# Chunks of 1024 columns in place of 512 for a 8192 x 8192 adjacency product with layer norm, x spread anew per chunk

## The chip, the cores and the metric

The kernel runs on one core of a Trainium2 chip. The metric is the device time of one execution in microseconds. The kernel before was run three times: 748.31, 749.22 and 751.08 us. A fourth execution was profiled.

## What is computed

```python
keep = (u >= P_DROP).astype(x.dtype)          # P_DROP = 0.1
x_drop = x * keep / (1.0 - P_DROP)
h = x + jnp.matmul(adj, x_drop)
out = (h - mean(h, -1)) / sqrt(var(h, -1) + 1e-5)
```

`x`, `u` and `out` are 8192 x 64, `adj` is 8192 x 8192, all float32, so `adj` is 268.4 MB and the others 2.1 MB each.

## The kernel before

The contraction runs over the columns of `adj`, so `adj` must lie with its columns on the partitions. It is loaded as it is, and VectorE transposes it in blocks of 32 x 32.

**Tiling.** The 8192 rows are G = 4 groups of 2048, each 16 tiles of 128 rows. Within a group the columns come in C = 16 chunks of KC = 512. A chunk is loaded in two halves of 8 tiles, a half in UH = 4 transfers of 512 KB (a partition gets two neighbouring rows, 512 columns or 2048 B of each). `adj_in` is a ring of three halves (RING = 3). SyncE issues these loads in order (L136 to L149) and before the fourth and each later half waits until the half three back is turned.

**Turning.** Per half, VectorE issues two transposes of 2048 elements a partition (`turn_half`, L191; one for each e = k mod 2, read with a step of two elements), from `adj_in` to `adj_t`, which holds two whole chunks. Before it turns chunk c it waits until TensorE has used chunk c - 2.

**Contracting.** A block of 32 columns sits in each of the four 32-partition quarters, so TensorE works with matmuls of 32 partitions: for each of J = 16 blocks and each quarter r one matmul of 32 x 64 weights (rows of x) against 512 rows of `adj`, into `acc[r]`, with even and odd blocks in the two halves of 64 partitions (`contract`, L304). A float32 matmul is two records in the trace; so a chunk is 128 records. The weights of quarter r must lie on quarter r: `x_rep` holds the whole dropped x in four copies. It is filled once in group 0: eight times TensorE multiplies a piece of 512 columns by the selection matrix `sel` (`spread_step`, L291), and ScalarE copies four banks to `x_rep` (`copy_spread`, L156).

**x and u.** Both are loaded in the beginning in four pieces each, the first by ScalarE's queue, the others by POOL's, in runs of 512 B. `drop` (L185) makes the dropped x. `x_sb` keeps x for the residual.

**After a group.** ScalarE copies the four `acc` to `sums` (L164), TensorE adds the eight parts of a row and turns them back with `fold` (L338), and VectorE adds x (`add_residual`, L219), takes the statistics (L224 to L233) between turns of the next group's chunks 2 to 5, and POOL takes the root, normalises and stores (L373 to L391).

**The end.** The last half is turned transfer by transfer (`turn_last_half`), the last chunk contracted in two halves of columns (`contract_last`, L321), and then comes everything after a group for 2048 rows: copies by ScalarE and VectorE, 16 tiles folded, `finish_rows` for the two halves, two stores of 256 KB.

The order of all this is written out by hand in each engine's program, and semaphores join them.

Of the kernel before, what the change touches and what calls it, by code (L numbers as in the profile page):

```python
# [15 lines left out]
ALU = mybir.AluOpType  # L16
COPY = mybir.ActivationFunctionType.Copy

P = 128
# [6 lines left out]
def build(nc, x, adj, u, out):  # L26
# [6 lines left out]
    KC = 512  # L33
    C = N // KC
    BLOCKS = KC // (B * E)
    J = KC // B
    COLS = TILES * B
    W = N // (P * E)
    PIECES = 4
    WP = W // PIECES  # L40
    STEPS = C // 2
    WS = W // STEPS
# [5 lines left out]
    LAST = G * C * HALVES - 1  # L48
    assert COLS == 512 and E * D == P and WS * E * D == 512 and SPAN == 2 * 512

# [4 lines left out]

    x_v = x.rearrange("(w p e) d -> p w (e d)", p=P, e=E)
    u_v = u.rearrange("(w p e) d -> p w (e d)", p=P, e=E)
    out_v = out.rearrange("(w p e) d -> p w (e d)", p=P, e=E)

    with ExitStack() as ctx:  # L60
# [14 lines left out]
        x_drop = x_rep[:, W - WP:W, :, :].rearrange("p w q f -> p (w q f)")  # L75
        sel = sb("sel", [P, P])
        fold = sb("fold", [P, D])
        sums = sb("sums", [P, TILES * P])
        h = sb("h", [P, SPAN])
# [10 lines left out]
        x_loaded = [sem(f"x_loaded{i}") for i in range(PIECES)]  # L90
# [3 lines left out]
        half_turned = sem("half_turned")  # L94
        chunk_used = sem("chunk_used")
# [10 lines left out]
        last_loaded = [sem(f"last_loaded{i}") for i in range(UH)]  # L106
        last_sums = [sem(f"last_sums{i}") for i in range(2)]
        last_rstd = sem("last_rstd")
        last_var = sem("last_var")
# [5 lines left out]
        def copy_last_sums(copy, q, b):  # L115
            rows = slice(b * TH, (b + 1) * TH)
            return copy(sums[:, :].rearrange("f (n q r) -> f q n r", q=Q, r=B)[:, q, rows],  # L117
                        acc[q][:, :].rearrange("f (n r) -> f n r", r=B)[:, rows])

        block = ctx.enter_context(nc.Block())  # L120

        def load_x(eng, i):
            cols = slice(i * WP * E * D, (i + 1) * WP * E * D)
            part = slice(i * WP, (i + 1) * WP)
            eng.dma_start(x_sb[:, cols].rearrange("p (w f) -> p w f", f=E * D), x_v[:, part, :]).then_inc(x_loaded[i], 16)
            eng.dma_start(x_drop[:, cols].rearrange("p (w f) -> p w f", f=E * D), u_v[:, part, :]).then_inc(x_loaded[i], 16)

        def store_last(eng, b):
            eng.wait_ge(last_rows[b], TH)
# [3 lines left out]
            eng.wait_ge(last_stored[b], 16)  # L133

        @block.sync
        def _(sp):  # L136
            def load_half(g, c, i):
                n = (g * C + c) * HALVES + i
                if n >= RING:
                    sp.wait_ge(half_turned, n - RING + 1)  # L140
                for v in range(UH):
                    dst = adj_in[:, (n % RING) * UH + v, :].rearrange("p (e k) -> p e k", e=E)
                    landed = last_loaded[v] if n == LAST else adj_loaded[n % RING]
                    sp.dma_start(dst, adj_v[g, i * UH + v, :, :, c * KC:(c + 1) * KC]).then_inc(landed, 16)  # L144

            for g in range(G):
                for c in range(C):
                    for i in range(HALVES):
                        load_half(g, c, i)  # L149
            store_last(sp, 1)  # L150

        @block.scalar
        def _(act):
            load_x(act, 0)

            def copy_spread(s):  # L156

                act.wait_ge(spread_ready, s + 1)
                for q in range(Q):
                    nc.scalar.activation(x_rep[:, s * WS:(s + 1) * WS, q, :],  # L160
                                         spread[q][:, :].rearrange("p (w f) -> p w f", f=E * D),
                                         COPY).then_inc(spread_copied, 1)

            def copy_sums(g):  # L164
                act.wait_ge(chunk_used, (g + 1) * C)
# [3 lines left out]

            for s in range(STEPS):  # L170
                copy_spread(s)
            copy_sums(0)
            for g in range(1, G - 1):
                act.wait_ge(agg_ready, 2 * g)
                copy_sums(g)
            act.wait_ge(agg_ready, 2 * (G - 1))
            act.wait_ge(chunk_used, G * C)
            for b in range(2):
                for q in range(2):
                    copy_last_sums(nc.scalar.copy, q, b).then_inc(last_sums[0], 1)  # L180
# [3 lines left out]
        def _(dve):  # L184
            def drop(i):  # L185
                cols = slice(i * WP * E * D, (i + 1) * WP * E * D)
                dve.wait_ge(x_loaded[i], 32)
                nc.vector.scalar_tensor_tensor(out=x_drop[:, cols], in0=x_drop[:, cols], scalar=P_DROP,  # L188
                                               in1=x_sb[:, cols], op0=ALU.is_ge, op1=ALU.mult).then_inc(x_dropped, 1)

            def turn_half(g, c, i):  # L191

                n = (g * C + c) * HALVES + i
                slot = n % RING
                dve.wait_ge(adj_loaded[slot], (n // RING + 1) * UH * 16)
                if i == 0 and n >= 2 * HALVES:
                    dve.wait_ge(chunk_used, g * C + c - 1)  # L197
                src = adj_in[:, slot * UH:(slot + 1) * UH, :].rearrange("p u (t k s e) -> p e (u t) k s", t=E, s=B, e=E)
                dst = adj_t[:, c % 2, :].rearrange("p (k e i n r) -> p i e n k r", e=E, i=HALVES, n=TILES // HALVES, r=B)[:, i]
                for e in range(E):  # L200
                    last = nc.vector.transpose(dst[:, e], src[:, e])  # L201
                last.then_inc(half_turned, 1)

            def turn_last_half():

                slot = LAST % RING
                for v in range(UH):
                    dve.wait_ge(last_loaded[v], 16)
                    src = adj_in[:, slot * UH + v, :].rearrange("p (t k s e) -> p e t k s", t=E, s=B, e=E)
                    dst = adj_t[:, (C - 1) % 2, :].rearrange("p (k e u t r) -> p u e t k r", e=E, u=UNITS, t=E, r=B)[:, UH + v]  # L210
                    for e in range(E):
                        last = nc.vector.transpose(dst[:, e], src[:, e])  # L212
                last.then_inc(half_turned, 1)

            def turn_chunk(g, c):
                for i in range(HALVES):
                    turn_half(g, c, i)

            def add_residual(g, b):  # L219
                nc.vector.scalar_tensor_tensor(out=h[:, b * 512:(b + 1) * 512], in0=agg[b][:, :], scalar=1.0 / (1.0 - P_DROP),  # L220
# [213 lines left out]
```

## Time and profile before

| | us |
|---|---|
| median of three runs | 749.22 |
| the profiled execution | 750.63 |
| its span | 748.6 |
| VectorE busy | 603.8 (81%) |
| TensorE busy | 552.2 (74%) |
| ScalarE busy | 25.2 (3%) |
| POOL busy | 34.9 (5%) |

Busy time is the sum of an engine's instructions in the span. The mean granted TensorE clock was 0.887 of full speed. The rows of the trace used below are the profiler's: each instruction has its line in the program, what it writes and reads, and, if it waited, who released it. DMA rows count packets, the bytes they carry, and the time they took as a share of 16 engines; since an engine may have two packets under way, shares can come to a little over 100%. Packets under 512 B in the middle of the kernel are the records that announce a landing. Numbers before an `x` or after it count instructions.

### The profile page before, as it was taken

How to read it: one execution, taken by the hardware profiler on the slowest of the kernel's cores; microseconds unless marked ns; L12 is line 12 of the kernel's file. 1: busy time of each engine (PE TensorE's matmuls, PEld its weight loads, DVE VectorE, ACT ScalarE, POOL GpSimd, SP SyncE). 2: the span in 40 equal slices, each digit the busy share in tenths (PEclk: the TensorE clock that was granted, in tenths of full speed). 3: DMA queues.
4: the chain of work that ended last, by engine and by line, in shares of the span. 5: the costliest groups of instructions: out<-in, count | busy, mean ns of one | idle time of the engine just before them, and what ended most of it. 6: DMA issues, size and time to landing. Idle time of an engine off the chain costs nothing.

```text
span 748.6 us, 18192 instructions
## 1 busy us (share of the span) xinstructions
PE 552.2 (74%) x8512; PEld 216.1 (29%) x8512; DVE 603.8 (81%) x427; ACT 25.2 (3%) x49; POOL 34.9 (5%) x36
## 2 busy tenths in 40 slices
PE   1269788687887766867888787687779787668784
PEld 0023222232333222322244232222224332223333
DVE  1588987888879987888878988788887997788875
ACT  1011100111000000000010000000000000000000
POOL 4000000000000300000000040000000040000001
PEclk9998989899989899889899988989899888999987
DMA  9999999999999999999999999999999999999951
GB/s 292 361 387 387 387 386 387 382 379 386 386 385 385 379 388 386 386 386 383 387 386 377 383 389 387 386 381 383 386 386 386 383 379 391 387 384 386 387 203 29
DMA packets 143770, 275.91 MB, mean 369 GB/s; under 512 B 8400, under 2 KB 11472, under 8 KB 143696
## 3 DMA queue, kind: packets, MB, share of 16 engines
q1 hardware_dynamic: 139792, 268.73, 97.9%
q0 software_dynamic: 1296, 4.72, 1.9%
q8 instruction: 66, 1.08, 0.6%
q10 hardware_dynamic: 2608, 1.31, 0.6%
q14 instruction: 8, 0.07, 0.0%
HBM read 272.63 MB, written 2.10 MB: 367 GB/s over the span
## 4 chain that ended last, share of the span: by engine, by line
DMA 56%; DVE 27%; SPq 11%; issue 4%; PE 3%; DVEq 0%
DMA adj_in<-adj 56%; DVE adj_t L201 25%; SPq L144 11%; PE acc L315 1%; PE acc L332 1%; DVE stats L226 1%; DVE mean_var L230 0%; DVE h L286 0%; PE spread L341 0%; DVE h L220 0%; DVE sums L117 0%; DVE var_eps L244 0%; DVEq L60 0%; DVEq L197 0%; DVE var_eps L233 0%
## 5 line engine op out<-in xcount | busy, mean ns | idle before, releaser
L201 DVE STREAM_TRANSPOSE adj_t<-adj_in 128x2048 f32<-128x2048 f32 x254 | 571.7, 2290 | 119.0 <-DMA adj_in<-adj 118.9
L315 PE MATMUL acc<-adj_t,x_rep 32*64 32x512 f32 x8064 | 520.5, 668 | 169.8 <-DVE adj_t L201 169.8
L315 PEld LDWEIGHTS acc<-adj_t,x_rep 32*64 32x64 f32 x8064 | 192.9, 149 | 493.2 <-issue 276.5
L375 POOL TENSOR_TENSOR rstd<-var_eps,neg_half 128x16 f32<-128x16 f32 x3 | 8.8, 2931 | 580.6 <-DVE var_eps L233 580.6
L160 ACT ACTIVATE x_rep<-spread 128x512 f32<-128x512 f32 x32 | 16.5, 602 | 157.9 <-PE spread L300 157.9
L300 PE MATMUL spread<-x_rep,sel 32*128 32x512 f32 x64 | 10.1, 702 | 15.5 <-DVE x_rep L188 15.5
L168 ACT ACTIVATE sums<-acc 128x512 f32<-128x512 f32 x12 | 6.2, 602 | 378.4 <-PE acc L315 378.4
L341 PEld LDWEIGHTS spread<-fold,sums 128*128 128x128 f32 x128 | 14.8, 192 | 6.3 <-issue 6.3
L341 PE MATMUL spread<-fold,sums 128*128 128x64 f32 x128 | 15.7, 277 | 1.0 <-DVE sums L117 1.0
L188 DVE SCALAR_TENSOR_TENSOR x_rep<-x_rep,x_sb 128x1024 f32<-128x1024 f32 x4 | 4.8, 1194 | 14.2 <-DMA x_rep<-u 14.2
L414 POOL TENSOR_TENSOR rstd<-var_eps,neg_half 128x8 f32<-128x8 f32 x2 | 3.3, 1650 | 124.7 <-DVE var_eps L244 124.7
L300 PEld LDWEIGHTS spread<-x_rep,sel 32*128 32x128 f32 x64 | 2.7, 198 | 21.2 <-DVE x_rep L188 15.5
L226 DVE BATCH_NORM_STATS2 stats<-h 128x6 f32<-128x64 f32 x64 | 8.5, 208 | 0.1
L117 DVE COPY sums<-acc 128x256 f32<-128x256 f32 x4 | 1.4, 418 | 7.0 <-PE acc L332 7.0
L332 PE MATMUL acc<-adj_t,x_rep 32*64 32x256 f32 x256 | 7.1, 374 | 0.0
L117 ACT COPY sums<-acc 128x256 f32<-128x256 f32 x4 | 1.2, 386 | 171.9 <-PE acc L332 171.9
L220 DVE SCALAR_TENSOR_TENSOR h<-spread,x_sb 128x512 f32<-128x512 f32 x8 | 5.1, 670 | 1.6 <-PE spread L341 1.6
L332 PEld LDWEIGHTS acc<-adj_t,x_rep 32*64 32x64 f32 x256 | 5.7, 131 | 1.7 <-issue 0.5
L384 POOL TENSOR_TENSOR h<-h,rstd 128x1024 f32<-128x1024 f32 x3 | 5.7, 1904 | 0.4
L380 POOL TENSOR_TENSOR h<-h,mean_var 128x1024 f32<-128x1024 f32 x3 | 5.7, 1907 | 0.0
L212 DVE STREAM_TRANSPOSE adj_t<-adj_in 128x512 f32<-128x512 f32 x8 | 4.8, 669 | 0.0
L230 DVE BATCH_NORM_AGGREGATE mean_var<-stats 128x2 f32<-128x6 f32 x64 | 4.7, 149 | 0.1
(17 smaller groups left out, 17.7 us busy)
## 6 DMA issues: line engine op xcount, KB each, us to landing
adj_in<-adj SPq DMA_DIRECT2D x512, 512.0 KB, 7.9
x_sb<-x POOLq DMA_DIRECT2D x3, 512.0 KB, 12.2
x_rep<-u POOLq DMA_DIRECT2D x3, 512.0 KB, 13.8
out<-h POOLq DMA_DIRECT2D x3, 512.0 KB, 7.3
x_sb<-x ACTq DMA_DIRECT2D x1, 512.0 KB, 5.2
x_rep<-u ACTq DMA_DIRECT2D x1, 512.0 KB, 13.0
out<-h ACTq DMA_DIRECT2D x1, 256.0 KB, 2.3
out<-h SPq DMA_DIRECT2D x1, 256.0 KB, 2.3
```

Source lines behind the costliest of these rows:

```text
L144: sp.dma_start(dst, adj_v[g, i * UH + v, :, :, c * KC:(c + 1) * KC]).then_inc(landed, 16)
L160: nc.scalar.activation(x_rep[:, s * WS:(s + 1) * WS, q, :], spread[q][:, :].rearrange("p (w f) -> p w f", f=E * D), COPY).then_inc(spread_ ...
L168: nc.scalar.activation(dst, acc[q][:, :].rearrange("f (n r) -> f n r", r=B), COPY).then_inc(sums_copied, 1)
L201: last = nc.vector.transpose(dst[:, e], src[:, e])
L226: nc.vector.bn_stats(out=stats[:, n, :], in_=h[:, n * D:(n + 1) * D]).then_inc(stats_ready, 1)
L300: last = nc.tensor.matmul(spread[q][:, :], sel[part, :], x_drop[part, s * 512:(s + 1) * 512], start=True, stop=True)
L315: last = nc.tensor.matmul(acc[r][half * D:(half + 1) * D, :], x_rep[part, c * (W // C) + w, q, half * D:(half + 1) * D], adj_t[part, c % 2 ...
L332: last = nc.tensor.matmul(acc[r][half * D:(half + 1) * D, cols], x_rep[part, c * (W // C) + w, q, half * D:(half + 1) * D], adj_t[part, c ...
L341: last = nc.tensor.matmul(agg[b][:, n * D:(n + 1) * D], sums[:, tile * P:(tile + 1) * P], fold[:, :], start=True, stop=True)
L375: nc.gpsimd.tensor_tensor(rstd[:, :], var_eps[:, :], neg_half[:, :], ALU.pow).then_inc(rstd_ready, 1)
L380: nc.gpsimd.tensor_tensor(h_rows, h_rows, mean_var[:, :, 0:1].broadcast_to([P, TILES, D]), ALU.subtract).then_inc(centred, 1)
L384: nc.gpsimd.tensor_tensor(h_rows, h_rows, rstd[:, :].rearrange("p (n d) -> p n d", d=1).broadcast_to([P, TILES, D]), ALU.mult).then_inc(ro ...
```

## The change

- KC is 1024: C = 8 chunks a group, 32 in all. A half is 4 transfers of 1 MB, each run 4096 B. The ring is still three halves, so twice the bytes.
- Column k of a chunk is k = 256 q + 8 s + e: partition s of a turned block, quarter buffer q, block e. A turn is one transpose of 2048 elements a partition for one quarter q and one half i, read with a step of eight elements. `adj_t` holds one chunk in four quarter buffers; turn (q, i) waits until TensorE has used quarter q of the chunk before.
- x and u are loaded chunk by chunk with runs of 2048 B (eight rows of 64 on a partition), x by way of `sums` as four stages; only the dropped x (`x_drop`) stays. `x_rep` holds two chunks, and TensorE and ScalarE spread x anew for each of the 32 chunks.
- The residual x is loaded to `h` before each group's end, by POOL's queue, after the store that empties `h`.
- The last chunk is turned and contracted by halves of the rows. The sums of the first half of all columns' rows are copied and folded while the second half comes; for the second half of the rows the sums up to the last chunk are folded early as well, and only those of the last chunk come after it. The normalising at the end is two instructions over 512 elements a half, on POOL for the first and VectorE for the second.

```diff
-    KC = 512
+    KC = 1024
...
-        adj_t = sb("adj_t", [P, 2, J * COLS])
-        x_sb = sb("x_sb", [P, W * E * D])
-        x_rep = sb("x_rep", [P, W, Q, E * D])
...
+        adj_t = sb("adj_t", [P, Q, KE * COLS])
+        x_drop = sb("x_drop", [P, C, PIECE])
+        x_rep = sb("x_rep", [P, 2, Q, PIECE])
...
+        TURN_ORDER = ((0, 0), (1, 0), (2, 0), (0, 1), (3, 0), (1, 1), (2, 1), (3, 1))
...
+        def load_x(eng, i):
+            eng.dma_start(x_in[:, i % STAGES, :], x_k[i]).then_inc(x_loaded[i], 16)
+            eng.dma_start(x_drop[:, i, :], u_k[i]).then_inc(x_loaded[i], 16)
...
             for g in range(G):
                 for c in range(C):
                     for i in range(HALVES):
-                        load_half(g, c, i)
+                        n = (g * C + c) * HALVES + i
+                        if n >= RING:
+                            m, half = divmod(n - RING, HALVES)
+                            sp.wait_ge(turned, turns(m, Q - 1, half))
+                        for v in range(UH):
+                            dst = adj_in[:, (n % RING) * UH + v, :].rearrange("p (e k) -> p e k", e=E)
+                            sp.dma_start(dst, adj_v[g, i * UH + v, :, :, c * KC:(c + 1) * KC]).then_inc(adj_loaded[n % RING], 16)
...
             def copy_spread(s):
                 act.wait_ge(spread_ready, s + 1)
+                if s >= 2:
+                    act.wait_ge(quarter_used, (s - 1) * Q)
                 for q in range(Q):
...
+            def turn(n, q, i):
+                m = n * HALVES + i
+                slot = m % RING
+                dve.wait_ge(adj_loaded[slot], (m // RING + 1) * UH * 16)
+                if n > 0:
+                    dve.wait_ge(quarter_used, (n - 1) * Q + q + 1)
+                src = adj_in[:, slot * UH:(slot + 1) * UH, :].rearrange("p u (t q s e) -> p q (u t) e s", t=E, q=Q, s=B, e=KE)
+                dst = adj_t[:, q, :].rearrange("p (e i n r) -> p i n e r", e=KE, i=HALVES, n=TH, r=B)
+                nc.vector.transpose(dst[:, i], src[:, q]).then_inc(turned, 1)
...
+            def chunk(g, c):
+                n = g * C + c
+                for turn_no, (q, i) in enumerate(TURN_ORDER):
+                    if turn_no == 3:
+                        if g == 0 and c + 1 < C:
+                            drop(c + 1)
+                        if g > 0 and c in (2, 3):
+                            row_stats(g - 1, c - 2)
+                        if g > 0 and c == 4:
+                            aggregate_stats(g - 1)
+                        if g > 0 and c == 5:
+                            add_eps(g - 1)
+                    if turn_no == 5 and g > 0 and c == 1:
+                        add_residual(g - 1)
+                    turn(n, q, i)
...
+            for g in range(G):
+                for c in range(C):
+                    n = g * C + c
+                    if n == LC:
+                        break
+                    contract(g, c, 0)
+                    contract(g, c, 1)
+                    if g > 0 and c == 1:
+                        pe.wait_ge(h_ready, 2 * g)
+                    spread_step(n + 1)
+                    contract(g, c, 2)
+                    contract(g, c, 3)
+                    if g > 0 and c == 0:
+                        fold_group(g - 1)
+            pe.wait_ge(spread_copied, CHUNKS * Q)
+            for q in range(Q):
+                contract_last(q, 0)
+            pe.wait_ge(sums_copied, G * Q)
...
+            def load_residual(g):
+                pool.dma_start(h[:, :].rearrange("p (w f) -> p w f", f=E * D),
+                               x_v[:, g * UNITS:(g + 1) * UNITS, :]).then_inc(h_loaded, 16)
...
             for g in range(G - 1):
                 normalise(g)
                 store(g)
+                pool.wait_ge(out_stored, (g + 1) * 16)
+                load_residual(g + 1)
```

How the instructions stand now. VectorE before, chunks 6 and 7 of group 0 (`chunk_used`: TensorE has used a whole chunk; `adj_loaded`: a half has landed):

```order
L201 STREAM_TRANSPOSE adj_t<-adj_in 128x8x8x32 [waits chunk_used,adj_loaded0]
L201 STREAM_TRANSPOSE adj_t<-adj_in 128x8x8x32
L201 STREAM_TRANSPOSE adj_t<-adj_in 128x8x8x32 [waits adj_loaded1]
L201 STREAM_TRANSPOSE adj_t<-adj_in 128x8x8x32
L201 STREAM_TRANSPOSE adj_t<-adj_in 128x8x8x32 [waits chunk_used,adj_loaded2]
L201 STREAM_TRANSPOSE adj_t<-adj_in 128x8x8x32
L201 STREAM_TRANSPOSE adj_t<-adj_in 128x8x8x32 [waits adj_loaded0]
L201 STREAM_TRANSPOSE adj_t<-adj_in 128x8x8x32
```

VectorE with the change, one chunk of 1024 of group 0 (the drop reads x from its stage in `sums`; `quarter_used`: TensorE has used one quarter of a chunk), and the first turns of the next:

```order
L215 STREAM_TRANSPOSE adj_t<-adj_in 128x8x8x32 [waits quarter_used,adj_loaded0] x3
L203 SCALAR_TENSOR_TENSOR x_drop<-x_drop,sums 128x512 [waits x_loaded7]
L215 STREAM_TRANSPOSE adj_t<-adj_in 128x8x8x32 [waits quarter_used,adj_loaded1]
L215 STREAM_TRANSPOSE adj_t<-adj_in 128x8x8x32 [waits quarter_used,adj_loaded0]
L215 STREAM_TRANSPOSE adj_t<-adj_in 128x8x8x32 [waits quarter_used,adj_loaded1] x3
L215 STREAM_TRANSPOSE adj_t<-adj_in 128x8x8x32 [waits quarter_used,adj_loaded2] x3
```

The 1024 columns are eight transposes in both. Before, the pairs follow the landings one by one; now three turns of the first half stand ahead of the first of the second half, and the fifth turn, the last to read the first half, behind it.

TensorE before, two chunks of group 0 with one spread:

```order
L315 MATMUL acc<-adj_t,x_rep 64x512 [waits spread_copied,half_turned]
L315 MATMUL acc<-adj_t,x_rep 64x512 x63
L315 MATMUL acc<-adj_t,x_rep 64x512 [waits spread_copied,half_turned]
L315 MATMUL acc<-adj_t,x_rep 64x512 x63
L300 MATMUL spread<-x_rep,sel 128x512 [waits spread_copied,x_dropped]
L300 MATMUL spread<-x_rep,sel 128x512 x3
```

TensorE with the change, one chunk of group 0:

```order
L312 MATMUL acc<-adj_t,x_rep 64x512 [waits spread_copied,turned]
L312 MATMUL acc<-adj_t,x_rep 64x512 x31
L312 MATMUL acc<-adj_t,x_rep 64x512 [waits turned]
L312 MATMUL acc<-adj_t,x_rep 64x512 x31
L306 MATMUL spread<-x_drop,sel 128x512 [waits spread_copied,x_dropped]
L306 MATMUL spread<-x_drop,sel 128x512 x3
L312 MATMUL acc<-adj_t,x_rep 64x512 [waits turned]
L312 MATMUL acc<-adj_t,x_rep 64x512 x31
L312 MATMUL acc<-adj_t,x_rep 64x512 [waits turned]
L312 MATMUL acc<-adj_t,x_rep 64x512 x31
```

The matmuls of `acc` are 128 instructions for 1024 columns in both; they come in four pieces of 32 now, each with a wait for its turn, and a spread stands in each chunk, after the second piece.

TensorE before, from the last group's start to the end:

```order
L341 MATMUL spread<-fold,sums 128x64 x8
L315 MATMUL acc<-adj_t,x_rep 64x512 x64
L341 MATMUL spread<-fold,sums 128x64 x8
L315 MATMUL acc<-adj_t,x_rep 64x512 x832
L332 MATMUL acc<-adj_t,x_rep 64x256 x128
L341 MATMUL spread<-fold,sums 128x64 x16
```

And with the change (L372 and L380 are the folds for the second half of the rows):

```order
L306 MATMUL spread<-x_drop,sel 128x512 x4
L312 MATMUL acc<-adj_t,x_rep 64x512 x64
L312 MATMUL acc<-adj_t,x_rep 64x256 x128
L339 MATMUL spread<-fold,sums 128x64 x8
L372 MATMUL spread<-fold,sums 128x64 x8
L312 MATMUL acc<-adj_t,x_rep 64x256 x128
L380 MATMUL spread<-fold,x_drop 128x64 x8
```

The folds of the first half of the rows, and the early ones of the second, stand between the two halves of the last contraction.

## Rows read from the trace of the kernel before

**Rows 1.** The page: span, DMA's share and rate in 40 slices.
```profile
span 748.6 us, 18192 instructions
...
DMA  9999999999999999999999999999999999999951
GB/s 292 361 387 387 387 386 387 382 379 386 386 385 385 379 388 386 386 386 383 387 386 377 383 389 387 386 381 383 386 386 386 383 379 391 387 384 386 387 203 29
```

**Rows 2.** The page: the chain that ended last, by engine.
```profile
DMA 56%; DVE 27%; SPq 11%; issue 4%; PE 3%; DVEq 0%
```

**Rows 3.** The waits, whole span: us in total, times, longest.
```profile
PE acc L315 <- DVE adj_t L201: 169.8, 61, 15.6
...
DVE adj_t L201 <- DMA adj_in<-adj: 118.9, 113, 7.7
...
SPq L144 <- DVE adj_t L201: 352.7, 124, 4.1
```

**Rows 4.** Timeline (start, us, work) and one window (PEclk: granted clock).
```profile
342.24 7.13 PE L315 MATMUL acc<-adj_t,x_rep 32*64 32x512 f32 x128 [0.91 <-DVE adj_t L201]
...
343.10 4.51 DVE L201 STREAM_TRANSPOSE adj_t<-adj_in 128x2048 f32<-128x2048 f32 x2 [0.91 <-DMA adj_in<-adj]
...
348.43 4.51 DVE L201 STREAM_TRANSPOSE adj_t<-adj_in 128x2048 f32<-128x2048 f32 x2 [0.83 <-DMA adj_in<-adj]
352.99 0.24 PEld L315 LDWEIGHTS acc<-adj_t,x_rep 32*64 32x64 f32 x16 [4.50 <-DVE adj_t L201]
...
352.99:361.81 8.82, 8.82 (x128) 3.37 (x128) 7.10 (x4) 0.00 (x0) 0.00 (x0) 0.81 1.05 387
```

**Rows 5.** The page: groups, busy us, mean ns, idle before.
```profile
L201 DVE STREAM_TRANSPOSE adj_t<-adj_in 128x2048 f32<-128x2048 f32 x254 | 571.7, 2290 | 119.0 <-DMA adj_in<-adj 118.9
...
L160 ACT ACTIVATE x_rep<-spread 128x512 f32<-128x512 f32 x32 | 16.5, 602 | 157.9 <-PE spread L300 157.9
L300 PE MATMUL spread<-x_rep,sel 32*128 32x512 f32 x64 | 10.1, 702 | 15.5 <-DVE x_rep L188 15.5
```

**Rows 6.** DMA between 300 and 400 us: packets, MB, share.
```profile
DMA packets 19928, 38.55 MB, mean 386 GB/s; under 512 B 1173, under 2 KB 1173, under 8 KB 19918
...
q1 hardware_dynamic: 19918, 38.39, 104.5%
```

**Rows 7.** DMA between 2 and 4 us, ScalarE's queue.
```profile
q10 hardware_dynamic: 839, 0.43, 72.4%
```

**Rows 8.** The page: DMA of POOL's queue, whole span.
```profile
q0 software_dynamic: 1296, 4.72, 1.9%
```

**Rows 9.** Timeline, VectorE at the start.
```profile
16.39 4.51 DVE L201 STREAM_TRANSPOSE adj_t<-adj_in 128x2048 f32<-128x2048 f32 x2 [0.96 <-DMA adj_in<-adj]
```

**Rows 10.** DMA between 714 and 730 us, 40 slices.
```profile
GB/s 394 369 394 389 394 374 394 394 369 394 384 405 364 364 297 256 241 225 169 143 51 0 0 0 0 0 0 0 0 0 0 0 0 0 0 41 0 0 0 0
```

**Rows 11.** Timeline, the end.
```profile
726.68 7.09 PE L332 MATMUL acc<-adj_t,x_rep 32*64 32x256 f32 x256
...
733.95 1.20 ACT L117 COPY sums<-acc 128x256 f32<-128x256 f32 x4 [171.85 <-PE acc L332]
...
734.80 3.76 PE L341 MATMUL spread<-fold,sums 128*128 128x64 f32 x32 [1.03 <-DVE sums L117]
...
739.50 0.68 DVE L220 SCALAR_TENSOR_TENSOR h<-spread,x_sb 128x512 f32<-128x512 f32 x1
...
740.22 1.11 DVE L226 BATCH_NORM_STATS2 stats<-h 128x6 f32<-128x64 f32 x8
741.37 0.64 DVE L230 BATCH_NORM_AGGREGATE mean_var<-stats 128x2 f32<-128x6 f32 x8
...
742.30 1.64 POOL L414 TENSOR_TENSOR rstd<-var_eps,neg_half 128x8 f32<-128x8 f32 x1 [0.95 <-DVE var_eps L244]
...
745.87 0.40 SPq L131 DMA_DIRECT2D out<-h  x1
```

More of the change, by code:

```diff
@@ L185, in drop @@
             def drop(i):
-                cols = slice(i * WP * E * D, (i + 1) * WP * E * D)
                 dve.wait_ge(x_loaded[i], 32)
[L188 to L202, printed above, removed]
@@ new lines, in last_rows_part @@
+            def last_rows_part(b):
+                tiles = range(b * TH, (b + 1) * TH)
+                for k in range(b + 1):
+                    dve.wait_ge(last_agg, b + k + 1)
+                    size = TH // (b + 1)
+                    cols = slice((b * TH + k * size) * D, (b * TH + (k + 1) * size) * D)
+                    nc.vector.scalar_tensor_tensor(out=h[:, cols], in0=spread[b + k + b][:, 0:size * D], scalar=1.0 / (1.0 - P_DROP),
+                                                   in1=h[:, cols], op0=ALU.mult, op1=ALU.add).then_inc(last_h, 1)
+                for k in range(b + 1):
+                    dve.wait_ge(last_h, b + k + 1)
+                    size = TH // (b + 1)
+                    for n in range(b * TH + k * size, b * TH + (k + 1) * size):
+                        nc.vector.bn_stats(out=stats[:, n, :], in_=h[:, n * D:(n + 1) * D]).then_inc(last_stats, 1)
+                dve.wait_ge(last_stats, (b + 1) * TH)
+                for n in tiles:
+                    nc.vector.bn_aggr(out=mean_var[:, n, :], in_=stats[:, n, :]).then_inc(last_aggregated, 1)
+                dve.wait_ge(last_aggregated, (b + 1) * TH)
@@ L311, in contract @@
+            def contract(g, c, q):
+                n = g * C + c
+                pe.wait_ge(turned, turns(n, q, 1))
+                if q == 0:
+                    pe.wait_ge(spread_copied, (n + 1) * Q)
+                for e in range(KE):
                     for r in range(Q):
-                        if c == 0 and j == 0 and g > 0:
+                        if c == 0 and q == 0 and e == 0 and g > 0:
                             pe.wait_ge(sums_copied, (g - 1) * Q + r + 1)
-                        part = slice(r * B, (r + 1) * B)
@@ new lines, in fold_tiles, with fold_group @@
+            def fold_tiles(dst, src, tiles, start=True, stop=True):
+                for k, n in enumerate(tiles):
+                    last = nc.tensor.matmul(dst[:, k * D:(k + 1) * D], src[:, n * P:(n + 1) * P], fold[:, :], start=start, stop=stop)
+                return last
+            def fold_group(g):
+                pe.wait_ge(const_ready, 3)
+                pe.wait_ge(sums_copied, (g + 1) * Q)
+                pe.wait_ge(spread_copied, ((g + 1) * C + 2) * Q)
+                for b in range(2):
+                    fold_tiles(agg[b], sums, range(b * TH, (b + 1) * TH)).then_inc(agg_ready, 1)
@@ L408, in _ @@
                                     pattern=[[-1, D]], channel_multiplier=1).then_inc(const_ready, 1)
+            for i in range(STAGES, C):
+                pool.wait_ge(x_dropped, i - STAGES + 1)
+                load_x(pool, i)
+            load_residual(0)
             for g in range(G - 1):
```

324 lines of the change are left out of this document (135 added, 189 removed).

## The prediction

> **What bounds the kernel now.** I read the page from the top. Its forty slices [rows 1] are the first thing to see: the DMA engines stand at 9 in all but the last two, and from the third on move 377 to 391 GB/s, mostly 383 to 388. No other engine is near that. The chain [rows 2] gives DMA 56% and DVE 27%; one might read into that a kernel that is one quarter VectorE. The waits say otherwise [rows 3]: VectorE waits 113 times for a load of `adj`, TensorE waits for VectorE, and what SyncE waits for (352.7 us) is a buffer of a ring whose next load isn't due yet. The timeline of one stretch shows the beat [rows 4]: a pair of transposes of 4.51 us starts at 343.10 and the next at 348.43, each after 0.8 to 0.9 us of waiting for its half chunk. So 2.10 MB arrive every 5.4 us, and VectorE is done before the next lot is there. The whole is a stream of 268.4 MB of `adj` through 16 DMA engines; the time is that stream, what else the same engines must move, and a tail.
>
> **Term 1, the packets of `adj`: -34.0 us.** A chunk of 1024 columns makes each run in memory 4096 B in place of 2048 B. Loads from SyncE move one run per packet: in 100 us in the middle [rows 6] there are 19918 packets, 1173 of them under 512 B (landing records), so 18745 of 2048 B, which is the 38.39 MB. 16 engines that never rest spend 1600 us there: 85.4 us per thousand packets, 85.4 ns each. What a packet of 4096 B costs isn't in a row of this queue. I take it from a line through two sizes. In the window from 2 to 4 us ScalarE's queue brings nearly only packets of 512 B: 839 in 72.4% of 16 x 2 us, so 27.6 ns each [rows 7]. The slope is (85.4 - 27.6) / 1536 = 0.0376 ns per byte, the rest is 27.6 - 19.3 = 8.3 ns for a packet of any size, and 4096 B then take 154.2 + 8.3 = 162.5 ns. All of `adj` took 131072 x 85.4 / 16 = 699.6 us; it will take 65536 x 162.5 / 16 = 665.6 us. The bounds: 699.6 us if bytes alone count (gain nothing), and some 40 us of gain if the landing records, which halve too, and the rounding hide one or two more nanoseconds of fixed cost. I take 34.0, since only a fixed cost explains both rows.
>
> The Trainium skill weighs against the size of this (DMA: Bandwidth & Descriptors, section Why small descriptors are slow): it states a fixed overhead of about 3 cycles per packet, at the 850 MHz that page gives 3.5 ns. By that the term would be 65536 x 3.5 / 16 = -14.5 us and the time near 740 us. The rows show more than twice that overhead, and I go by them.
>
> **Term 2, the first loads of x and u: -2.1 us.** The first piece came through ScalarE's queue in 2048 packets of 512 B, 2048 x 27.6 / 16 = 3.5 us; now it is 256 packets of 2048 B, 1.4 us. The rest comes through POOL's queue, which packs runs into packets of 4096 B: its 4.72 MB are 1152 of them and 144 landing records in 1.9% of 16 x 748.6 us [rows 8], so at most 197.6 ns each. 3 MB were 768 x 197.6 / 16 = 9.5 us; 3.5 MB are 896 packets, now of two runs, each at most 2 x 85.4: 9.6 us.
>
> **Term 3, the residual: +6.3 us.** x is no longer kept, so `load_residual` brings 512 KB four times in runs of 512 B: 4 x 128 x 197.6 / 16. Nothing hides a byte of it, since the engines that carry it are the bound; below it goes to 5.5 us if the packets go at 2 x 85.4.
>
> **What is off the path.** *VectorE.* Transposes stay 256 of 2048 elements (the order of the instructions, above). At 2.26 us (4.51 for two [rows 4]) a chunk needs 8 x 2.26 = 18.0 us, against 2 x 10.3 = 20.6 us of new loading; the drops and the statistics go in where VectorE waits anyway, ahead of the first turn of the second half (0.6 to 1.5 us a chunk). The cover left is about 2 us a chunk. *TensorE.* A chunk is 2 x 7.13 = 14.3 us [rows 4] plus a spread of x, now in every chunk: 10.1 / 8 = 1.3 us [rows 5], 24 more of them, 30 us in all, hidden as long as 15.6 is under 20.6. *ScalarE.* 96 more copies of 16.5 / 32 = 0.52 us [rows 5], 2.1 us a chunk on an engine with little else; their new wait, for the chunk two back, is over by then. *POOL.* It now waits for its store before it loads the residual; behind that stands only the next group's root, 150 us later, and VectorE's add of the residual, which needs the load, comes in the next group's second chunk. TensorE's spread there waits for that add and has been waiting for the same chunk's turns anyway. *The ring.* Count from the landing of a chunk's first half, T. Three turns end at T+6.8, the fourth waits for the second half at T+10.3, the fifth ends at T+14.8 and frees the first buffer; the queue runs dry at T+20.6. That leaves 5.8 us in which SyncE issues four loads and their first bytes come. VectorE starts the next chunk at T+21.6, so it is 1 us late there and regains it at the fourth turn. *Quarter buffers.* With TensorE at full clock the third quarter is contracted by T+25.6 (3.6 us each and 1.3 us for the spread, from T+12.5, none before its last turn) and is wanted by VectorE at T+26.1; the fourth by T+29.2, wanted at T+33.2. So TensorE may be 0.5 us late without a wait, and 3 us before VectorE is late at its fourth turn; the ring then holds some 4 us more before a load waits.
>
> **Term 4, the end: +2 us.** Now the last bytes land near 722.2 [rows 10] and the span ends at 748.6, 26.4 us later. In the new one count from the last landing, D. The first half of the last chunk is turned by D-0.3, and its 4 x 1.77 us of matmuls (7.09 / 4 [rows 11]) start once the chunk before is done, D-1.7, so they end at D+5.4. Four copies (2.1 us), folds of 16 tiles (3.76 us) and then the second half's 7.1 us, turned long before (D+9.0), bring TensorE to D+18.4. Copies 1.3, folds of 8 tiles 1.9, add and statistics of what is left 1.7, root 1.65, one multiply over 512 elements 0.7, and from the store's issue to the end 2.7 us [rows 11]: D+28.4. Between 0 and +7, the latter with TensorE at its lower clock in that stretch.
>
> **Sum.** D moves by -34.0 - 2.1 + 6.3 = -29.8 us, the span by -27.8 us. The profiled execution ran 750.6 us with a span of 748.6, the median of the three runs is 749.2; against the median that gives **721.5 us**. What a measurement here can tell from no change is about 0.5%, 3.7 us.
>
> **Rivals.**
> *A, slower: bytes are the bound.* If memory gives 386 GB/s whatever the run length, term 1 is nothing, and the 2 MB of residual and the tail stand alone: -2.1 + 6.3 + 2 = +6, **755 us**. It decides once 4096 B take over 169.3 ns. For it: the even 386 in every slice, and POOL's 4096 B packets at up to 197.6 ns. Against: those are eight runs each, and 512 B at 27.6 ns are too dear for bytes alone. Chance 0.05. The same page of the Trainium skill (section Bandwidth) names a per-core HBM limit of about 358 GB/s that binds loads; the trace doesn't agree, as 386 GB/s flow.
> *B, a smaller fixed cost.* Short packets may be dear for a reason that long ones don't share. With half of the 8.3 ns, term 1 is -17: **739 us**. Chance 0.06.
> *C, slower: VectorE becomes the bound through its read step.* The transposes read every second element before, every eighth now, and no row shows a step of eight. From 2.57 us each (20.6 / 8) VectorE sets the pace, from about 2.7 us the kernel is slower than before (the first landing before 20 us, as it was before 16.39 with half the bytes [rows 9], 256 turns, 20 us of other work on VectorE, 18 us after the last turn). With twice the time per element it is 256 x 4.4 + 58, over **1150 us**. Against: with a step of two 2048 elements take 2290 ns, 1.1 ns each [rows 5], and the dense add of 512 takes 0.68 us, 1.3 ns each [rows 11], so a step by itself costs nothing. Chance 0.08. The Trainium skill (Vector Engine (DVE) Microarchitecture Reference, the access granule of adjacent pairs) has a port at full rate only on runs of two adjacent words, with 1.7 to 2.5 ns a column otherwise; by that a transpose would already take 3.5 us or more, and [rows 5] has 2.29.
> *D, one buffer per quarter is too little.* TensorE waited 3.62 us, and the chunk that then began at 352.99 took 8.82 us at a granted clock of 0.81, the one before 7.13 [rows 4]. In the new kernel it idles some 4 us a chunk in one piece, and the first quarters may run at the lower level. If it is late by more than the 7 us above, the loads wait. Half a microsecond lost per chunk is 16 us: **737 us**. Chance 0.05.
>
> **How the numbers follow.** The forecast has 0.76. Its own bounds are -6 (fixed cost) and -3 (tail, residual) below, +5 (tail) above; B and D reach 739, so 712 to 738 us holds the forecast and most of both; A and C are left out (0.13). Faster by over 0.5%: 0.76 + 0.06 + 0.05, less 0.02 for a D that costs twice as much and more: 0.85. Slower: A and most of C, 0.12. Same: 0.03.
>
> **What would show it.** In the new profile: over 402 GB/s in the middle slices and half the packets in the queue of `adj`, each recorded near 163 to 170 ns; turns still 2.2 to 2.3 us; VectorE's waits for `adj` at the fourth turn of a chunk, 2 to 3 us; no wait of VectorE for TensorE's quarters of more than a microsecond; the residual's four loads and a last landing near 692 us; a tail of 28 us. The prediction is wrong if the rate stays at 386 (A), if a turn takes over 2.5 us (C), or if the slices show gaps in DMA (D).

## The result, and the profile after

The changed kernel takes **1018.65 us** (median of 4 runs, 1017.21 to 1018.94), the kernel before 748.76 (4 runs). The ratio is 1.360, 95% interval 1.356 to 1.363: 270 us slower, where 27 us faster was forecast. The page of the changed kernel:

```profile
span 1016.7 us, 18936 instructions
...
DVE  1999999999999999999999999999999999999996
...
DMA  9978876667876668877777866679877768867720
GB/s 355 391 268 330 331 269 246 263 244 304 330 269 243 255 244 317 315 266 294 266 255 303 329 237 259 241 268 364 313 257 266 268 228 325 301 239 274 297 93 22
...
q1 hardware_dynamic: 70160, 268.71, 70.4%
...
L215 DVE STREAM_TRANSPOSE adj_t<-adj_in 128x2048 f32<-128x2048 f32 x256 | 964.0, 3833 | 12.8 <-DMA adj_in<-adj 12.8
L312 PE MATMUL acc<-adj_t,x_rep 32*64 32x512 f32 (+1 forms) x8448 | 539.9, 658 | 404.3 <-DVE adj_t L215 404.3
...
L171 ACT ACTIVATE x_rep<-spread 128x512 f32<-128x512 f32 x128 | 66.1, 604 | 879.2 <-PE spread L306 879.2
```

Answering [rows 1], DMA is no longer at 9: it moves 272 GB/s over the span and has gaps. VectorE stands at 9 in 38 of 40 slices, 986.4 us busy of 1016.7. The row of L215 says why: its transposes have the 2048 elements a partition of L201 in [rows 5], and there are 256 of them, but one takes 3833 ns in place of 2290. TensorE and ScalarE do what the prediction counted: 24 more spreads, and 128 copies of 66.1 / 128 = 0.52 us. The waits, to hold against [rows 3]:

```profile
PE acc L312 <- DVE adj_t L215: 404.3, 65, 26.3
...
DVE adj_t L215 <- DMA adj_in<-adj: 12.8, 1, 12.8
...
SPq L158 <- DVE adj_t L215: 747.9, 61, 17.0
```

VectorE's turns wait for a load of `adj` once, at the start (before it was 113 times), and never for TensorE. SyncE now waits 748 us for VectorE. The timeline of one chunk:

```profile
401.67 30.09 DVE L215 STREAM_TRANSPOSE adj_t<-adj_in 128x2048 f32<-128x2048 f32 x8
...
405.51 5.97 PE L312 MATMUL acc<-adj_t,x_rep 32*64 32x512 f32 x64 [11.75 <-DVE adj_t L215]
...
413.01 3.69 PE L312 MATMUL acc<-adj_t,x_rep 32*64 32x512 f32 x64 [1.53 <-DVE adj_t L215]
...
416.64 1.14 PE L306 MATMUL spread<-x_drop,sel 32*128 32x512 f32 x8
...
417.71 7.12 PE L312 MATMUL acc<-adj_t,x_rep 32*64 32x512 f32 x128
```

Eight transposes take 30.09 us back to back, 3.76 each, where 18.0 were counted against 20.6 us of loading. TensorE follows and is done with each quarter before VectorE needs its buffer again. The rate of the loads between 400 and 500 us, in slices of 2.5 us, stops and starts:

```profile
GB/s 362 18 0 0 167 380 415 415 333 308 411 424 416 100 0 0 203 367 401 403 347 403 413 406 410 398 36 7 151 382 410 419 342 285 410 421 418 125 0 7
```

In its fullest slices it is 400 to 424 GB/s, above the mean of 386 before, which fits term 1 (k8_stream_4k, below, measures it alone). VectorE's turns took the gain away and more: rival C.

### The profile page after: what moved, and what is told of

The parts are those of the page before. It is cut to its first block, busy times and chain, and to the rows that moved or that the text cites. A ratio compares the mean times of both kernels' runs of the same rounds, so it can differ in the third digit from the quotient of the medians.

```text
span 1016.7 us, 18936 instructions
## 1 busy us (share of the span) xinstructions
PE 592.4 (58%) x8848; PEld 225.2 (22%) x8848; DVE 986.4 (97%) x408; ACT 76.8 (8%) x149; POOL 43.1 (4%) x50
## 4 chain that ended last, share of the span: by engine, by line
DVE 61%; issue 30%; PE 6%; DMA 2%; POOL 0%; POOLq 0%; DVEq 0%; SPq 0%
DVE adj_t L215 59%; PE acc L312 5%; DMA adj_in<-adj 2%; DVE stats L228 1%; PE spread L339 1%; PE spread L306 0%; DVE x_drop L203 0%; DVE h L222 0%; DVE mean_var L233 0%; POOLq L60 0%; DVEq L212 0%; SPq L158 0%; POOL rstd L409 0%; DVE stats L267 0%; POOL h L442 0%
## 5 line engine op out<-in xcount | busy, mean ns | idle before, releaser
L215 DVE STREAM_TRANSPOSE adj_t<-adj_in 128x2048 f32<-128x2048 f32 x256 | 964.0, 3833 | 12.8 <-DMA adj_in<-adj 12.8
L312 PE MATMUL acc<-adj_t,x_rep 32*64 32x512 f32 (+1 forms) x8448 | 539.9, 658 | 404.3 <-DVE adj_t L215 404.3
L171 ACT ACTIVATE x_rep<-spread 128x512 f32<-128x512 f32 x128 | 66.1, 604 | 879.2 <-PE spread L306 879.2
L306 PE MATMUL spread<-x_drop,sel 32*128 32x512 f32 x256 | 37.4, 655 | 8.4 <-DVE x_drop L203 8.4
L306 PEld LDWEIGHTS spread<-x_drop,sel 32*128 32x128 f32 x256 | 10.2, 186 | 33.9 <-issue 25.5
L203 DVE SCALAR_TENSOR_TENSOR x_drop<-x_drop,sums 128x512 f32<-128x512 f32 x8 | 5.2, 651 | 7.6 <-DMA x_drop<-u 7.6
L142 POOL DMA_DIRECT2D sums<-x x7 | 4.0, 570 | 83.1 <-DVE x_drop L203 82.2
L387 POOL DMA_DIRECT2D h<-x x4 | 3.6, 896 | 14.8 <-DMA out<-h 14.8
L143 POOL DMA_DIRECT2D x_drop<-u x7 | 3.8, 538 | 0.0
L222 DVE SCALAR_TENSOR_TENSOR h<-spread,h 128x512 f32<-128x512 f32 x6 | 3.7, 650 | 0.0
L372 PE MATMUL spread<-fold,sums 128*128 128x64 f32 x16 | 3.6, 421 | 0.0
L372 PEld LDWEIGHTS spread<-fold,sums 128*128 128x128 f32 x16 | 3.5, 333 | 0.0
```

Of the source, the lines that this page charges most:

```text
L171: nc.scalar.activation(x_rep[:, s % 2, q, :], spread[q][:, :], COPY).then_inc(spread_copied, 1)
L203: nc.vector.scalar_tensor_tensor(out=x_drop[:, i, :], in0=x_drop[:, i, :], scalar=P_DROP, in1=x_in[:, i % STAGES, :], op0=ALU.is_ge, op1=A ...
L215: nc.vector.transpose(dst[:, i], src[:, q]).then_inc(turned, 1)
L306: last = nc.tensor.matmul(spread[q][:, :], sel[part, :], x_drop[part, s % C, :], start=True, stop=True)
L312: return nc.tensor.matmul(acc[r][half * D:(half + 1) * D, cols], x_rep[part, (g * C + c) % 2, q, e * D:(e + 1) * D], adj_t[part, q, e * CO ...
L372: nc.tensor.matmul(spread[2 + b][:, k * D:(k + 1) * D], sums[:, n * P:(n + 1) * P], fold[:, :], start=(k == 0), stop=False)
```

## The experiments

k2, k3, k8 and k9 were run once each, the others four or five times. Intervals are 95% and for the ratio to the kernel before on the same chip (749.1 to 749.6 us there). k4 to k7 and k10 are k1_step2 with one more edit, and their diffs are against it.

**k1_step2: only the read step undone.**

```diff
-    x_k = x.rearrange("(c p e) d -> c p (e d)", p=P, e=KE)
+    x_k = x.rearrange("(c w p e) d -> c p w (e d)", w=KE // E, p=P, e=E)
...
-                src = adj_in[:, slot * UH:(slot + 1) * UH, :].rearrange("p u (t q s e) -> p q (u t) e s", t=E, q=Q, s=B, e=KE)
+                src = adj_in[:, slot * UH:(slot + 1) * UH, :].rearrange("p u (t h k s e) -> p e h (u t) k s", t=E, h=2, s=B, e=E)
...
-                nc.vector.transpose(dst[:, i], src[:, q]).then_inc(turned, 1)
+                nc.vector.transpose(dst[:, i], src[:, q // 2, q % 2]).then_inc(turned, 1)
...
+                block = ((q % 2) * KE + e) // Q * E + q // 2
```

The last line gives each matmul the rows of x that belong to its block.

> The changed kernel with one thing undone: a turn reads every second element again (a quarter buffer holds eight blocks of one parity), so x and u come in runs of 512 B instead of 2048 B. Order and size of the writes, packets of 4096 B, quarter buffers and the end stay. Theory R (the read step of eight elements makes a transpose of 2048 elements 3.83 us long): turns of 2.25 to 2.3 us, and the time the prediction had for this case, 715 to 730 us. Rival W (the order of the writes to the quarter buffers, e inside n): turns still 3.8 us, about 1018 us. Rival T (traffic: larger packets written to SBUF, more readers, slow the transposes): turns still 3.8 us or near 3, over 850 us.

Measured: **738.48 us**, ratio 0.986 (0.983 to 0.990).

```profile
span 737.7 us, 18936 instructions
...
DMA  9999999999999999999999999999999999999901
GB/s 305 382 408 398 385 408 408 408 402 406 397 401 395 393 393 402 395 385 385 400 405 398 406 389 404 403 390 400 385 402 410 396 400 392 404 409 396 388 15 31
...
L215 DVE STREAM_TRANSPOSE adj_t<-adj_in 128x2048 f32<-128x2048 f32 x256 | 569.2, 2281 | 112.4 <-DMA adj_in<-adj 92.4
```

The turns are 2281 ns and DMA is at 9 again. The writes to the quarter buffers have the same order and size and the packets still carry 4096 B, so W falls, and T with it. The time is 280 us under the changed kernel's, although x and u in short runs take some 2 us back; 17 us to the forecast of 721.5 stay.

**k2_before_step8: only the read step done**, in the kernel before.

```diff
-                src = adj_in[:, slot * UH:(slot + 1) * UH, :].rearrange("p u (t k s e) -> p e (u t) k s", t=E, s=B, e=E)
+                src = adj_in[:, slot * UH:(slot + 1) * UH, :].rearrange("p u (t w s e) -> p w (u t) e s", t=E, s=B, e=8)
```

> The kernel before with one thing changed: its two transposes a half read every eighth element, eight blocks from 256 columns, instead of every second; the columns are permuted against x, so what is multiplied is not the right pairing. Packets stay 2048 B and the writes stay as they are. Theory R: the 254 full transposes take 3.8 us each and the time is about 254 x 3.83 + 45 = 1015 to 1030 us. Rivals W and T: transposes of 2.29 us and 749 us.

Measured: 1018.79 us. The read step alone, with nothing else of the change, gives the changed kernel's time.

```profile
L201 DVE STREAM_TRANSPOSE adj_t<-adj_in 128x2048 f32<-128x2048 f32 x254 | 955.4, 3846 | 5.2 <-DMA adj_in<-adj 5.1
```

**k3_steps: the price by itself.**

```diff
+                base = adj_in[:, 0:4, :]
+                return bass.AP(base.tensor, base.offset, [list(base.ap[0]), [512, 8], [mid, 8], [step, 32]])
...
+            for i in range(4):
+                again(nc.vector.transpose(land(i), view(8, 1)))
```

> The kernel before with a block behind its last store, when nothing else runs: transposes of 2048 elements with read steps 1 to 9, 12 and 16, four of each, and plain copies of VectorE and ScalarE with steps 1, 2 and 8. Theory R: step 2 takes 2.25 us and step 8 about 3.8 us on the quiet core as well. Rival T: both 2.25 us when quiet. By the Trainium skill's rule of adjacent pairs (Vector Engine (DVE) Microarchitecture Reference) every step but 1 would be slow, step 2 too, 3.5 us and more; the trace of before already has step 2 at 2.26 us, so I expect a cost that comes in somewhere between 2 and 8, and copies of VectorE that show the same. ScalarE: no expectation, 1.8 us or 3.

Measured, as groups of VectorE and ScalarE after the last store (columns as in [rows 5]). Transposes: L323 is step 1, L325 step 2, L327 step 3, L329 step 4, L337 step 8, L343 step 16. Copies: VectorE L349 step 2, L351 step 8; ScalarE L194 step 2, L197 step 8:

```profile
L197 ACT ACTIVATE adj_t<-adj_in 128x2048 f32<-128x2048 f32 x4 | 15.5, 3877 | 0.1
...
L337 DVE STREAM_TRANSPOSE adj_t<-adj_in 128x2048 f32<-128x2048 f32 x4 | 15.3, 3835 | 0.1
...
L329 DVE STREAM_TRANSPOSE adj_t<-adj_in 128x2048 f32<-128x2048 f32 x4 | 15.2, 3798 | 0.1
...
L343 DVE STREAM_TRANSPOSE adj_t<-adj_in 128x2048 f32<-128x2048 f32 x4 | 14.4, 3606 | 0.1
L327 DVE STREAM_TRANSPOSE adj_t<-adj_in 128x2048 f32<-128x2048 f32 x4 | 11.7, 2923 | 0.1
L325 DVE STREAM_TRANSPOSE adj_t<-adj_in 128x2048 f32<-128x2048 f32 x4 | 9.2, 2312 | 0.1
L323 DVE STREAM_TRANSPOSE adj_t<-adj_in 128x2048 f32<-128x2048 f32 x4 | 9.2, 2312 | 2.5 <-DMA out<-h 2.4
L194 ACT ACTIVATE adj_t<-adj_in 128x2048 f32<-128x2048 f32 x4 | 8.2, 2038 | 200.6 <-DVE adj_t L352 200.5
L351 DVE COPY adj_t<-adj_in 128x2048 f32<-128x2048 f32 x4 | 8.0, 2010 | 0.1
...
L349 DVE COPY adj_t<-adj_in 128x2048 f32<-128x2048 f32 x4 | 4.9, 1227 | 0.1
```

Steps 1 and 2 cost the same, 3 is between, and from 4 on a transpose takes 3.6 to 3.84 us (steps 5, 6, 7, 9 and 12: 3830, 3802, 3832, 3822, 3730 ns). A step of 8 whose runs all start on a multiple of 8 takes 3836 ns, so at this step it makes no difference where the runs start; why 3 lies between isn't shown. The other two readers pay too: from step 2 to step 8 VectorE's plain copy goes from 1.23 to 2.01 us, ScalarE's from 2.04 to 3.88 us. Nothing else ran, so T is out a second time.

**k5_no_residual: term 3 by itself.** The loads of the residual for groups 1 to 3 are taken out; where VectorE waited for such a load it now waits for the store before it.

```diff
                 pool.wait_ge(out_stored, (g + 1) * 16)
-                load_residual(g + 1)
```

> The kernel of k1_step2 without the residual's loads for groups 1 to 3 (1.5 MB in runs of 512 B; h then adds the normalised rows of the group before, so the output leaves out the residual). By term 3 of the prediction that is 3 x 128 x 197.6 / 16 = 4.7 us less. If the mix of POOL's packets with the stream costs more than its own bytes, as the dips to 254 to 300 GB/s at the stores and loads suggest, 6 to 10 us less; if they fit in idle moments of the engines, 0 to 3 us.

Measured: 731.20 us, ratio 0.976 (0.972 to 0.980), 7.3 us under k1_step2. By the medians three loads cost 7.3 us, where term 3 has 4.7. But the two ratios (0.972 to 0.980 here, 0.983 to 0.990 for k1_step2) leave that difference uncertain by some 4 us either way, so 4.7 isn't excluded.

**k4_half_first: another order of the turns.**

```diff
-        TURN_ORDER = ((0, 0), (1, 0), (2, 0), (0, 1), (3, 0), (1, 1), (2, 1), (3, 1))
+        TURN_ORDER = ((0, 0), (1, 0), (2, 0), (3, 0), (0, 1), (1, 1), (2, 1), (3, 1))
...
-                    if turn_no == 3:
+                    if turn_no == 4:
```

> The kernel of k1_step2 with the order of the turns changed: all four quarters of the first half, then all four of the second, so that the first half's buffer is free after the fourth turn and not behind the wait for the second half. In k1_step2 the rate of the loads is 408 GB/s in some stretches and 394 to 400 in others, 398 in the mean of 40 to 700 us, and engines stand idle just after the fifth turn. Theory L (the loads are issued too late, some of the 16 engines run dry): SyncE issues about 4 us earlier, the mean rate rises to 404 to 408 GB/s, the last load lands 8 to 12 us earlier, the time falls to 724 to 731 us. Rival M (4096 B packets are now and then slow in memory, whatever is queued): rate 398 GB/s still, 735 to 741 us. Rival P (TensorE's quarters now hold VectorE up, since the fourth quarter is wanted at once): waits of VectorE for TensorE of 1 to 3 us a chunk, time as in k1_step2 or above.

Measured: 770.25 us, ratio 1.028 (1.026 to 1.030): rival P. VectorE's turns wait 80 times for TensorE, 114.8 us in all or 3.6 us a chunk, where 1 to 3 were expected (k1_step2 has 19.9 us in all). Its timeline:

```profile
165.59 2.31 DVE L215 STREAM_TRANSPOSE adj_t<-adj_in 128x2048 f32<-128x2048 f32 x1 [2.36 <-PE acc L313]
169.02 2.31 DVE L215 STREAM_TRANSPOSE adj_t<-adj_in 128x2048 f32<-128x2048 f32 x1 [1.12 <-PE acc L313]
171.26 0.65 DVE L203 SCALAR_TENSOR_TENSOR x_drop<-x_drop,sums 128x512 f32<-128x512 f32 x1
171.83 11.07 DVE L215 STREAM_TRANSPOSE adj_t<-adj_in 128x2048 f32<-128x2048 f32 x5
...
191.96 15.62 DVE L215 STREAM_TRANSPOSE adj_t<-adj_in 128x2048 f32<-128x2048 f32 x7 [1.12 <-PE acc L313]
...
213.37 2.31 DVE L215 STREAM_TRANSPOSE adj_t<-adj_in 128x2048 f32<-128x2048 f32 x1 [1.12 <-PE acc L313]
```

The fourth quarter is wanted while TensorE is still at it. Two turns, the four contractions behind them and a spread now form a circle, from 191.96 to 213.37 us here: 21.4 us, longer than the 20.6 of a chunk's loading. This is rival D of the prediction. The order of the change avoids most of it, and not all: k1_step2 has 23 such waits, the longest of 1.8 us, where the prediction had none over a microsecond. What was lost to the circle and what to loads that were issued at other times isn't separated here, so this run doesn't decide between L and M.

**k6_spread_later: the circle made shorter.**

```diff
                     contract(g, c, 1)
+                    contract(g, c, 2)
                     if g > 0 and c == 1:
                         pe.wait_ge(h_ready, 2 * g)
                     spread_step(n + 1)
-                    contract(g, c, 2)
```

> The kernel of k1_step2 with TensorE's spread of the next chunk one piece later, behind the third quarter's contraction. Theory Q (the circle of turns and quarters is nearly as long as a chunk's loading: the turn of the second half of quarter 1, then three contractions and the spread, then the third quarter's next turn and the turn again): the circle is 1.1 us shorter, VectorE's waits for TensorE (19.9 us in k1_step2) go to under 5 us, the loads are issued earlier, and 3 to 10 us are won: 728 to 735 us. If the circle had slack everywhere (rival M, the memory itself), nothing: 736 to 741 us.

Measured: 737.38 us, ratio 0.985 (0.982 to 0.987). VectorE's waits for TensorE fell to 4.5 us as Q said, but the time only by 1.1 us, and the intervals overlap. Q's circle is real, and no gain from loosening it stands clear of the noise; the 3 to 10 us expected didn't come.

**k7_issue_later: lead taken away.**

```diff
-                            sp.wait_ge(turned, turns(m, Q - 1, half))
+                            sp.wait_ge(turned, turns(m, Q - 1, half) + 1 - half)
```

> The kernel of k1_step2 with SyncE waiting one turn more (2.3 us) before it loads into the buffer of a chunk's first half. Theory L (some DMA engines run dry before the next loads come): each chunk loses a part of the 2.3 us, 10 to 50 us in all, and the mean rate falls under 390 GB/s. Rival M (nothing runs dry, memory is slow at times): within 4 us of k1_step2.

Measured: 768.68 us, ratio 1.026 (1.023 to 1.028), 30 us more, or 0.94 us a chunk for 2.3 us less lead (the time between the issue of a load and the end of the loads queued before it). The mean rate between 40 and 690 us is 381 GB/s, 399 in k1_step2. Theory L holds, M doesn't.

**k10_free_early: lead given.** The fifth turn reads the other half's buffer, and SyncE waits for the third turn instead.

```diff
-                m = n * HALVES + i
+                m = n * HALVES + (1 if (q, i) == (3, 0) and n < LC else i)
...
-                            sp.wait_ge(turned, turns(m, Q - 1, half))
+                            sp.wait_ge(turned, turns(m, 2 if half == 0 and m < LC else 3, half))
```

> The kernel of k1_step2, in which the fifth turn of a chunk (fourth quarter, first half) reads the second half's buffer, which has landed by then, so that the first half's buffer is free after the third turn, 8 us earlier; lengths, order and waits between VectorE and TensorE stay. The fourth quarter's blocks of the first half hold the second half's rows, so that part of the product is wrong. Theory L: with 8 us more lead no DMA engine runs dry, the mean rate of 40 to 690 us goes from 399 to 404 to 408 GB/s, VectorE waits less at the fourth turn, and the time falls by 8 to 14 us, to 724 to 731 us. Rival M: 736 to 741 us as before.

Measured: 734.40 us, ratio 0.981 (0.979 to 0.983). The rate in 40 slices between 40 and 690 us, first k1_step2 (399 GB/s in the mean):

```profile
GB/s 408 396 382 408 407 408 403 408 402 398 398 405 390 389 399 404 387 387 382 401 402 404 400 408 381 409 402 390 394 393 402 400 407 394 398 393 400 410 407 387
```

And k10_free_early:

```profile
GB/s 408 396 382 408 409 408 408 409 408 408 407 409 408 407 408 408 408 400 403 406 408 403 390 404 409 408 403 401 399 399 406 409 388 381 411 409 409 398 401 403
```

The second is flatter and has a mean of 404, as L expected; the time fell by 4.1 us, not 8 to 14, and the two intervals just meet (0.983). The stream ends otherwise, too. From 690 us on, in slices of 0.4 us:

```profile
GB/s 307 205 225 195 205 205 215 225 184 225 205 195 174 154 92 51 41 0 0 0 0 0 0 0 0 41 0 0 0 0 0 0 0 0 41 0 0 0 0 0
```

Only half the rate is left, and the last bytes land at 696.8 us, 7 us before k1_step2's. So not all of the gain in the middle reaches the end: some of the engines seem to have finished, while others still had their share to bring.

**k8_stream_4k and k9_stream_2k: term 1 by itself.** The ring's wait is on its own landing, and everything behind it is left out:

```diff
-                            sp.wait_ge(turned, turns(m, Q - 1, half))
+                    sp.wait_ge(adj_loaded[n % RING], (n // RING) * UH * 16)
```

> Only the loads of adj with runs of 4096 B and a ring of three halves, each freed by its own landing, and one store of zeros; all arithmetic is left out. By the prediction's term 1 (162.5 ns a packet) 65536 x 162.5 / 16 = 666 us and some 12 us around it, 403 GB/s; by the records of k1_step2 (median 159 ns, 408 GB/s in its best stretches) 658 + 12 = 670 us. Rival M: dips as in k1_step2 and 398 GB/s, 674 + 12 = 686 us.

> The same with runs of 2048 B: 268.4 MB at 386 to 388 GB/s, 692 to 696 us and some 8 us around it. If it were the kernel before that held its stream back and not the packets, it would come near k8_stream_4k.

Measured: 671.24 and 711.30 us. DMA between 100 and 200 us, with runs of 4096 B:

```profile
DMA packets 10628, 40.98 MB, mean 410 GB/s; under 512 B 624, under 2 KB 624, under 8 KB 10627
...
q1 hardware_dynamic: 10627, 40.97, 102.7%
```

With 2048 B:

```profile
DMA packets 20067, 38.69 MB, mean 387 GB/s; under 512 B 1183, under 2 KB 1183, under 8 KB 20066
...
q1 hardware_dynamic: 20066, 38.68, 105.3%
```

410 against 387 GB/s. The difference of the two kernels is 40.1 us. In the rates of the middle it is 268.4 / 0.387 - 268.4 / 0.410 = 39 us. k9 is 9 us above the 702 expected: 16 us of its span of 709.5 lie outside 268.4 / 0.387, where 8 were allowed; k8, with 15 outside, came out as expected. The kernels differ in the size of a half as well (4 MB and 2 MB), but in both the rate is even, so neither lacks queued loads. A stream alone gets 410 GB/s steadily from 4096 B runs, so memory isn't slow at times of itself, as M had it.

## Why the prediction was wrong

**The step that failed** is in rival C: "so a step by itself costs nothing". It read the price of a step of eight off a step of two, which the trace had at full rate, and gave C 0.08. The two aren't on one line: k3 has 2312 ns at two and 3835 at eight. So the entry "At 2.26 us a chunk needs 8 x 2.26 = 18.0 us" was 30.1 us, above the 20.6 of the loads, and the cover was gone. C itself was right as a mechanism. Its price was too high, since 4.4 us a turn was taken for what is 3.77; with 964.0 / 256 = 3.77 in its own sum, 256 x 3.77 + 58 = 1023 us, against a span of 1016.7. Its points of decision (2.57 and 2.7 us a turn) weren't tested: no run of the whole kernel has turns between 2.3 and 3.7 us.

The Trainium skill's rule on adjacent pairs (Vector Engine (DVE) Microarchitecture Reference, the SBUF access granule) was set aside because it would have made the step of two slow as well. There the runs differ from it: a step of two is at full rate. At eight its range of 1.7 to 2.5 ns a column, measured on an operation with two sources, holds for the transpose: 3766 / 2048 = 1.84. A rule that misses one row can still be right about a row that isn't there. It was the only price that the prediction had for a step of eight, and deserved more than 0.08.

**Term 1** was right in mechanism and 5 to 6 us small: 39 to 40.1 measured for 34.0, one run each. The line through 512 and 2048 B gave 403 GB/s, k8 has 410; k1_step2, with the rest of the kernel around the stream, keeps 399. Bytes alone (A) and the half fixed cost (B) are out. So is the 3-cycle overhead per packet (the Trainium skill, DMA: Bandwidth & Descriptors, section Why small descriptors are slow) as the whole cost: it gave 14.5 us.

**Term 2** can't be judged in k1_step2, which has 512 B runs again and gives back nearly all of those 2.1 us.

**Term 3** may be mis-sized: 7.3 / 3 = 2.4 us a load against 1.6, but the difference is within the noise. That a load costs more than its packets is not shown.

**The ring.** The trace of k1_step2 has the lead as it was worked out:

```profile
142.12 0.65 DVE L203 SCALAR_TENSOR_TENSOR x_drop<-x_drop,sums 128x512 f32<-128x512 f32 x1
145.38 15.48 DVE L215 STREAM_TRANSPOSE adj_t<-adj_in 128x2048 f32<-128x2048 f32 x7 [2.61 <-DMA adj_in<-adj]
...
149.91 10.15 SPq L158 DMA_DIRECT2D adj_in<-adj  x8
```

The second half has landed at 145.38 and two turns later, at 149.91, SyncE issues; the half then running takes 10.3 us, so its end is 145.38 + 10.3 - 149.91 = 5.8 us away. "That leaves 5.8 us" was taken as enough; k7 and k10 show it isn't: 2.3 us less costs 0.94 us a chunk, 8 us more wins 4 us in all. The likely reason, not shown by itself, is that the 16 engines don't end a half together and the first ones run dry.

**Term 4** was 5 us too small. In k1_step2 the last bytes land at 704.0 (slices of 0.4 us from 690) and the span ends at 737.7, 33.7 us later for 28.4:

```profile
GB/s 277 256 338 297 389 440 410 410 420 379 328 451 430 399 430 430 369 369 399 410 420 440 420 389 420 399 328 164 174 82 61 41 61 20 20 0 0 0 0 0
```

The timeline of that end:

```profile
710.13 2.06 ACT L182 ACTIVATE sums<-acc 128x512 f32<-128x512 f32 x4 [11.93 <-PE acc L313]
...
712.25 2.36 PE L340 MATMUL spread<-fold,sums 128*128 128x64 f32 x16 [2.22 <-ACT sums L182]
...
714.40 3.62 PE L373 MATMUL spread<-fold,sums 128*128 128x64 f32 x16
...
717.95 8.40 PE L313 MATMUL acc<-adj_t,x_rep 32*64 32x256 f32 x256
...
732.19 2.01 POOL L410 TENSOR_TENSOR rstd<-var_eps,neg_half 128x8 f32<-128x8 f32 x1 [10.44 <-DVE var_eps L272]
...
735.02 0.40 SPq L137 DMA_DIRECT2D out<-h  x1
```

The first half's contraction ended 6 us after the landing and not 5.4, about as said. But the folds took 5.8 us (712.25 to 718.02) for 3.76, and the second half's contraction 8.4 for 7.1. The granted clock was 1.00 up to 710 us, while TensorE worked without a pause; then it waited 2.2 us for ScalarE, and the clock was 0.73 from 710 to 718 us and 0.84 behind it. Before, the same folds and matmuls ran at 1.00. The last root took 2.01 us for 1.65. This was the +5 of the bounds.

Of the 17 us between forecast and k1_step2 the end is 5. The other 12 lie before the last landing: 704.0 for 722.2 - 29.8 = 692.4. Of these the short runs of x and u are 2, lead 4 and the residual perhaps 4 x 0.8 = 3; term 1's surplus of 5 to 6 stands against them. That leaves some 8 us that no run here isolates.

## What to carry to other kernels

A strided read that costs nothing at one step says nothing of the next one: measure the step that you will use, by a few instructions behind the last store, before a layout is built on it. Larger runs in memory are worth a few per cent of a load stream, but the gain goes to whoever is next, here an engine with 2 us of cover in 20. And when buffers get larger at the same number, count the lead for each load anew: what freed a buffer in time with small pieces may sit behind a wait now.

## What the runs showed of the hardware

- VectorE's transposes of float32: 2.31 us per 2048 elements at read steps of 1 and 2, 2.92 at 3, 3.6 to 3.84 from 4 to 16. Its plain copy takes 1.23, 1.23 and 2.01 us at steps 1, 2 and 8, ScalarE's 2.04 and 3.88 at 2 and 8.
- Loads with one run per packet: 387 GB/s with 2048 B, 410 with 4096 B, on one core with nothing else running (k9 and k8, one run each).
- Loads of 4 MB issued 5.8 us before those queued ahead of them end: 399 GB/s in the mean beside the rest of the kernel. With 8 us more lead it was 404, with 2.3 us less 381.
